# A two-layer graph network on one core: own-weight products ahead of the neighbour sums, and the sums in rounded parts

**Profiler page.** How to read it: one execution, slowest core, us unless ns; L and a number is a source line. 1 busy time by engine, 2 the same in 40 slices (tenths; PEclk the granted TensorE clock), 3 DMA queues, 4 the chain that set the end, 5 groups by cost and what they waited for, 6 DMA issues and landing times.

```text
span 1616.1 us, 18934 instructions
## 1 busy us (share of the span) xinstructions
PE 1475.7 (91%) x7301; PEld 976.5 (60%) x7301; DVE 680.1 (42%) x1242; ACT 370.9 (23%) x612; POOL 463.3 (29%) x449
## 2 busy tenths in 40 slices
PE   5999977999998799999999998999998679998996
PEld 3546744544557587666666744678866476554553
DVE  7422047788525624466666340424252651111110
ACT  2210002212020133344444405102151201000010
POOL 3100021002410121388888818102010121332111
PEclk9999999999999899999999999999999799999998
DMA  6000010004100022111110073003001947999995
GB/s 208 0 0 0 1 54 1 14 14 168 34 5 0 7 90 92 50 25 25 33 33 18 1 164 92 0 1 131 0 1 63 402 148 275 392 384 396 411 409 219
DMA packets 41675, 176.17 MB, mean 109 GB/s; under 512 B 6293, under 2 KB 6879, under 8 KB 39666
## 3 DMA queue, kind: packets, MB, share of 16 engines
q1 hardware_dynamic: 37561, 169.21, 29.2%
q0 software_dynamic: 3712, 5.40, 1.5%
q10 hardware_dynamic: 313, 0.35, 0.1%
HBM read 153.33 MB, written 19.05 MB: 107 GB/s over the span
## 4 chain that ended last, share of the span: by engine, by line
PE 74%; DVE 9%; DMA 8%; SPq 4%; issue 2%; POOL 1%; ACT 1%; another core or an unknown queue 0%; POOLq 0%; DVEq 0%; ACTq 0%
PE psum L1034 8%; PE psum L1025 6%; PE psum L1320 6%; PE psum L1191 5%; PE psum L1566 5%; PE psum L1048 4%; PE psum L1056 4%; SPq L431 4%; DMA arena<-in_w_down 4%; PE psum L1546 4%; PE psum L1306 3%; PE psum L1411 3%; DMA arena<-in_w_in 2%; PE psum L1308 2%; PE psum L1171 2%; PE psum L1180 2%
## 5 line engine op out<-in xcount | busy, mean ns | idle before, releaser
L703 POOL TENSOR_TENSOR arena<-arena 125x420 f32<-125x420 f32 x192 | 178.6, 930 | 28.0 <-ACT arena L933 0.9
L1566 PE MATMUL psum<-arena 128*39 128x512 f32 (+1 forms) x704 | 157.1, 603 | 10.4 <-DMA arena<-in_w_down 8.1
L1860 DVE TENSOR_REDUCE neg_max<-psum 125x1 fp32r<-125x1250 f32 x80 | 116.7, 1459 | 101.0 <-PE psum L1274 53.2
L933 ACT ACTIVATE arena<-psum 125x420 f32<-125x420 f32 x240 | 107.5, 521 | 124.3 <-PE psum L1308 124.3
L1566 PEld LDWEIGHTS psum<-arena 128*39 128x39 f32 (+1 forms) x704 | 52.2, 117 | 109.3 <-issue 104.8
L1025 PE MATMUL psum<-arena 128*128 128x512 f32 (+1 forms) x288 | 103.8, 522 | 3.9 <-DMA arena<-in_w_in 3.2
L1320 PE MATMUL psum<-arena 125*64 125x210 f32 x960 | 102.7, 349 | 0.0
L1546 PEld LDWEIGHTS psum<-arena 128*128 128x128 f32 (+1 forms) x704 | 95.6, 190 | 10.6 <-issue 7.0
L1546 PE MATMUL psum<-arena 128*128 128x156 f32 (+1 forms) x704 | 97.7, 301 | 4.5 <-DVE arena L2072 3.5
L787 POOL DMA_INDIRECT out_x<-arena,idx x32 | 44.9, 1402 | 198.6 <-DMA out_x<-arena,idx 111.0
L1306 PE MATMUL psum<-arena_r 128*125 128x420 f32 x240 | 92.5, 385 | 0.7 <-ACT arena_r L922 0.7
(11 more groups left out here) (372 smaller groups left out, 2458.1 us busy)
## 6 DMA issues: line engine op xcount, KB each, us to landing
arena<-in_w_down SPq DMA_DIRECT2D x96, 768.0 KB, 19.9
arena<-in_w_up SPq DMA_DIRECT2D x32, 682.5 KB, 19.8
arena<-in_w_down SPq DMA_DIRECT2D x32, 512.0 KB
a_spill<-arena SPq DMA_DIRECT2D x1, 5468.8 KB
adj<-a_spill SPq DMA_DIRECT2D x1, 5468.8 KB
bc<-k_dram SPq DMA_DIRECT2D x16, 312.5 KB, 4.2
gw<-in_gw SPq DMA_DIRECT2D x2, 2048.0 KB, 9.1
arena<-in_wkqv SPq DMA_DIRECT2D x1, 3072.0 KB, 18.6
```

The source lines that it names most:

```text
L703: pool.tensor_tensor(SUMS[rnd % 2], SUMS[rnd % 2], PT[s % P_RING], ALU.add).then_inc(sum_added, 1)
L933: act.activation(PT[s % P_RING], ring(step_entry(s))[:, 0:QW], ACT.Exp).then_inc(ring_done, 1)
L1566: ins = pe.matmul(o[64 * j:64 * j + CAP, :], ACTT[g % 2][0:w, f, at:at + CAP], DN[e % 5][0:w, f], start=f == 0, stop=f == FT - 1)
L1860: dve.tensor_reduce(neg_max[:, k:k + 1], max_bank[:, 0:N], AX.X, ALU.max, negate=True).then_inc(max_ready, 1)
```

**Timings so far.**

| | us |
|---|---|
| median of 3 runs | 1616.06 (1613.36 to 1617.21) |
| profiled execution, its own time | 1617.9 |
| its span in the profile | 1616.1 |
| TensorE busy in the span | 1475.7 (91%) |
| VectorE busy | 680.1 (42%) |
| last window copied out, first neighbour product starts | 385.3 |
| transposes of `ffn_t` drained, router starts | 565.1 |

**Task.**

```python
deg = jnp.maximum(segment_sum(jnp.ones(dst.shape), dst, num_segments=1250), 1.0)      # 20000 edges src -> dst
xn = _layernorm(x, axis=-1)
# graph part of layer 0, with xn as its x
h_self = jnp.einsum('nd,od->no', x, W_self)
neigh_sum = segment_sum(x[edge_src], edge_dst, num_segments=n)
neigh_mean = neigh_sum / jnp.maximum(deg, 1.0)[:, None]
h = h_self + jnp.einsum('nd,od->no', neigh_mean, W_neigh) + bias
h = (h - mu) * rsqrt(var + 1e-5) * gamma + beta
# layer 0 around it
x = x + graph(xn, ...) + mix(xn, ...)
x = x + ffn(_layernorm(x), ...)          # 3 candidate attentions, one chosen by a router on the mean
# layer 1: graph part (segment sum, two products with batch norms), mixing part, 32 experts with top-k
```

**Modification.** The own-weight products of all ten tiles (`self`, `self_end`) come first after the last window, drained with the bias into `H`; their parts are rounded on ScalarE and subtracted on GpSimd between the windows. The neighbour sums follow in two float32r passes (`xn_hi`, `xn_lo`) over counts that ScalarE rounds in place, once they are stored to DRAM; the remainder of the heavy counts is gathered and added by one product per chunk. The sums' parts are taken from PSUM without a copy between. The counts are spilled in two parts; degrees go to DRAM as one row of ten parts and come back as ten rows, which TensorE sums. The row maxima are found in four pieces between the drains. The normalisation ahead of `ffn_t` moves from VectorE to ScalarE.

```diff
 ROW = first_of([("mixln1_t", 12), ("edges", 2), ("v", 10), ("xn_t", 12), ("kptv", 4), ("ksum", 1), ("kw", 2),
-                ("y", 20), ("mixln2_t", 12), ("heavy_row", 3), ("heavy_node", 1), ("deg", 1), ("sage", 20),
+                ("y", 20), ("mixln2_t", 12), ("self", 8), ("heavy_row", 3), ("self_end", 2),
+                ("heavy_node", 1), ("deg", 1), ("neigh", TILES),
...
+SELF_ROW = [ROW["self"] + t if t < 8 else ROW["self_end"] + t - 8 for t in range(TILES)]
+SPLIT_COLS = WINDOWS_W1 * WINDOW
+SPILLS = 16 * 7
+N_ALIGNED = -(-N // 8) * 8
+MAX_TILES = (range(0, 3), range(3, 6), range(6, 8), range(8, 10))
...
-        XNT, AGGT = operand("xnt", F32, 2, 0, C, N), operand("aggt", F32, 7, 0, C, N)
+        XNT = operand("xnt", F32, 2, 0, C, N)
         XNT_PARTS = operand("xnt_hi", F32R, 8, 0, C, N), operand("xnt_lo", F32R, 2, 0, C, N)
-        AGGT_PARTS = operand("aggt_hi", F32R, 3, 0, C, N), operand("aggt_lo", F32R, 7, 0, C, N)
+        XN_PARTS = operand("xn_hi", F32R, 8, 0, TILES, D)[0:TOK], operand("xn_lo", F32R, 1, 0, TILES, D)[0:TOK]
+        ADJ0_R = operand("adj0_hi", F32R, 3, 0, TILES, N)[0:TOK]
+        AGG_AT = ((2, 0), (2, 2 * N_ALIGNED), (5, A_LAST + 4), (3, 0))
+        AGG_HI = [operand(f"agg_hi{c}", F32R, slot, at, 1, N)[:, 0] for c, (slot, at) in enumerate(AGG_AT)]
+        AGG_LO = [operand(f"agg_lo{c}", F32R, slot, at + N_ALIGNED, 1, N)[:, 0] for c, (slot, at) in enumerate(AGG_AT)]
+        AGG_PARTS = AGG_HI, AGG_LO
...
+            load("sage", sage_bias, a["sage_bias"].partition_broadcast(TOK))
+            sp.wait_ge(ln_out, 2 * TILES)
+            store_rows(spilled, xn_dram.rearrange("(t p) d -> p t d", p=TOK), XN)
             sp.wait_ge(cols_full, COL["qp"] + 2)
             load("router", WRT, a["w_router"].rearrange("p (k n) -> p k n", k=C))
             for q in range(4):
...
             sp.wait_ge(cols_full, COL["w1"] + 4)
             load("ws", WS, a["ws"].rearrange("p (k n) -> p k n", k=C))
+            spill = a_spill.rearrange("(t p) n -> p t n", p=TOK)
+            sp.wait_ge(win_free, WINDOWS_W1)
+            store_rows(spilled, spill[:, :, 0:SPLIT_COLS], ADJ[:, :, 0:SPLIT_COLS])
             sp.wait_ge(cols_full, COL["w2"] + TILES)
             load("wn", WN, a["wn"].rearrange("p (k n) -> p k n", k=C))
-            sp.wait_ge(cols_free, COL["w2"] + TILES)
-            sp.wait_ge(x_plus, 2 * TILES)
-            load("sage", bc_a, a["sage_bias"].partition_broadcast(TOK))
+            sp.wait_ge(win_free, WINDOWS)
+            sp.dma_start(deg_dram.rearrange("(o t) n -> o t n", o=1), ADJ_OUT[TOK:TOK + 1]).then_inc(spilled, 16)
+            store_rows(spilled, spill[:, :, SPLIT_COLS:N], ADJ[:, :, SPLIT_COLS:N])
+            sp.wait_ge(spilled, SPILLS)
+            load("deg", deg_parts, deg_dram)
+            sp.wait_ge(rows_full, SELF_ROW[-1] + 1)
             load("sage", bc_b, a["sage_gamma"].partition_broadcast(TOK))
             load("sage", bc_c, a["sage_beta"].partition_broadcast(TOK))
-            sp.wait_ge(win_free, WINDOWS)
-            store_rows(spilled, a_spill.rearrange("(t p) n -> p t n", p=TOK), ADJ)
-            sp.wait_ge(rows_full, ROW["sage"] + 20)
+            sp.wait_ge(rows_full, ROW["neigh"] + TILES)
             load("rw1", RW1, a["r_w1"].rearrange("p (k n) -> p k n", k=C))
             sp.wait_ge(sel_ready, 1)
-            sp.wait_ge(spilled, 32)
...
+            for c in range(C):
+                pool.wait_ge(x_hi, c + 1)
+                pool.tensor_tensor(XNT_PARTS[1][:, c], XNT[:, c], XNT_PARTS[0][:, c].bitcast(F32), ALU.subtract).then_inc(x_lo, 1)
+            for c in range(C):
+                pool.wait_ge(ws_hi, c + 1)
+                pool.tensor_tensor(WS_LO[:, c], WS[:, c], WS_HI[c].bitcast(F32), ALU.subtract).then_inc(ws_lo, 1)
+            pool.wait_ge(rows_free, ROW["heavy_node"] + 1)
+            pool.wait_ge(spilled, SPILLS)
+            for dst, table in ((heavy_counts, a_spill), (heavy_x0, xn_dram)):
+                pool.indirect_dma_start(
+                    out=dst, out_offset=None, in_=table,
+                    in_offset=bass.IndirectOffsetOnAxis(ap=heavy_idx[:], axis=0)).then_inc(heavy_gathered, 16)
             pool.wait_ge(loads["sage"], 3 * 16)
             pool.wait_ge(cols_free, COL["w2"] + TILES)
             for t in range(TILES):
                 pool.tensor_tensor(X[:, t], X[:, t], bc_c, ALU.add).then_inc(x_plus, 1)
...
             for i in range(2):
                 pool.wait_ge(wn_hi, i + 1)
                 ks = slice(2 * i, 2 * i + 2)
                 pool.tensor_tensor(WN_PARTS[1][:, ks], WN[:, ks], WN_PARTS[0][:, ks].bitcast(F32), ALU.subtract).then_inc(wn_lo, 1)
-            for g in range(3):
+            for g, (lo, hi) in enumerate(GROUPS):
                 rstd("sage", g)
-                rstd("ffn", g)
+                pool.wait_ge(ln_mv, LN_TILES["ffn", g])
+                pool.tensor_scalar(ln_rs[:, lo:hi], ln_mv_t[:, lo:hi, 1], LN_EPS, None, ALU.add).then_inc(ln_eps, 1)
+                pool.wait_ge(ln_eps, LN_NUMBER["ffn", g] + 1)
+                done(pool.tensor_tensor(ln_rs[:, lo:hi], ln_rs[:, lo:hi], minus_half[:, lo:hi], ALU.pow))
+                done(pool.tensor_tensor(ln_nm[:, lo:hi], ln_mv_t[:, lo:hi, 0], ln_rs[:, lo:hi], ALU.mult))
+                pool.tensor_scalar(ln_nm[:, lo:hi], ln_nm[:, lo:hi], -1.0, None, ALU.mult).then_inc(ln_rstd, 1)
             pool.wait_ge(sel_ready, 1)
             for c in range(C):
...
-            def drain_turned(stage, dst, affine=None, sums=None):
+            def drain_turned(stage, dst, affine=None, sums=None, ahead_of_last=None):
                 n = ROW[stage]
                 for g, (lo, hi) in enumerate(GROUPS):
+                    if g == 1 and ahead_of_last:
+                        ahead_of_last()
...
+            act.wait_ge(rows_free, ROW["xn_t"] + 12)
             for w in range(WINDOWS_W1, WINDOWS):
                 drain_window(w)
...
+                c = w - WINDOWS_W1
+                if c < C:
+                    act.activation(XNT_PARTS[0][:, c], XNT[:, c], ACT.Copy).then_inc(x_hi, 1)
+                elif c < 2 * C:
+                    act.wait_ge(loads["ws"], 16)
+                    act.activation(WS_HI[c - C], WS[:, c - C], ACT.Copy).then_inc(ws_hi, 1)
+            act.wait_ge(spilled, SPILLS)
+            act.wait_ge(heavy_found, 1)
+            for t in range(TILES):
+                act.activation(ADJ0_R[:, t], ADJ[:, t], ACT.Copy).then_inc(adj_hi, 1)
+            act.wait_ge(rows_full, SELF_ROW[-1] + 1)
+            for t in range(TILES):
+                act.activation(XN_PARTS[0][:, t], XN[:, t], ACT.Copy).then_inc(xn_hi, 1)
+            act.wait_ge(heavy_gathered, 32)
+            act.activation(heavy_hi_counts[:], heavy_counts, ACT.Copy).then_inc(heavy_hi, 1)
+            act.activation(heavy_x0_parts, heavy_x0, ACT.Copy).then_inc(heavy_hi, 1)
             act.wait_ge(loads["wn"], 16)
...
+            for i in range(2):
+                act.activation(WN_PARTS[0][:, 2 * i:2 * i + 2], WN[:, 2 * i:2 * i + 2], ACT.Copy).then_inc(wn_hi, 1)
+            for m in range(C):
+                act.wait_ge(cols_full, COL["agg0"] + m + 1)
+                for lo, hi in CHUNKS if m == C - 1 else [(0, N)]:
+                    act.activation(AGG_HI[m][:, lo:hi], col_psum(COL["agg0"] + m)[:, lo:hi], ACT.Copy).then_inc(agg_hi, 1)
+            def normalise_ffn(g):
+                act.wait_ge(ln_rstd, LN_NUMBER["ffn", g] + 1)
+                for t in range(*GROUPS[g]):
+                    act.activation(XL[:, t], X[:, t], ACT.Identity, scale=ln_rs[:, t:t + 1],
+                                   bias=ln_nm[:, t:t + 1]).then_inc(ln_out, 1)
+            normalise_ffn(0)
+            normalise_ffn(1)
+            drain_turned("ffn_t", XLT, sums=part_sum, ahead_of_last=lambda: normalise_ffn(2))
             act.wait_ge(rows_free, ROW["ffn_t"] + 12)
             for c in range(C):
...
             pe.wait_ge(win_free, WINDOWS)
...
+            pe.wait_ge(x_lo, C)
+            pe.wait_ge(ws_lo, C)
+            for t in range(TILES):
+                o = open_row(SELF_ROW[t])
+                for i, (x_part, w_part) in enumerate(SPLIT_PASSES):
+                    for c in range(C):
+                        ins = pe.matmul(o[0:TOK, :], XNT_PARTS[x_part][:, c, tok(t)], WS_LO[:, c] if w_part else WS_HI[c],
+                                        start=i == 0 and c == 0, stop=i == 2 and c == C - 1)
+                ins.then_inc(rows_full, 1)
+                if t == 7:
                     pe.wait_ge(heavy_found, 1)
                     for i, (lo, hi) in enumerate(GROUPS):
                         o = open_row(ROW["heavy_row"] + i)
-                        for t in range(lo, hi):
-                            ins = pe.matmul(o[0:1, (t - lo) * TOK:(t - lo + 1) * TOK], row_max[:, t:t + 1],
+                        for k in range(lo, hi):
+                            ins = pe.matmul(o[0:1, (k - lo) * TOK:(k - lo + 1) * TOK], row_max[:, k:k + 1],
```

(156 more changed lines are left out.)

23 lines of the change are left out of this document (6 added, 17 removed).

**After the run.** Run time went down by 1.3%.

The changed kernel takes 1595.08 us (median of 4 runs, 1588.63 to 1597.78) against 1615.39 us (1613.36 to 1617.21, 4 runs) of the kernel before: ratio 0.987, 95% interval 0.9854 to 0.9886. That is 20 us less, faster as forecast, but 3 us above the upper end of the range and only 55% of the 37 us that were predicted.

A forecast was written before the change was run, and what follows sets the result against it. TensorE was taken to set the pace from last window to router, VectorE in two parts; about 141 us there against 179.8, 39 less, with 2 given back for contention, gave 1579 us, range 1569 to 1592.

The forecast's parts named there:

- The main cause of the gain: Last window to router: float32 sums (84.6 us) and 12.2 us behind them removed, two float32r passes added; 39 us less.
- this stretch at 141: Last window to router: own products, sums and neighbour products together take about 141 us against 179.8.
- Nothing but 2 us for contention: Of the 39 us gained between last window and router, 2 are given back for contention between GpSimd and VectorE.
- the strongest way to a slower kernel: Moved roundings and subtractions slow one-hots, late transfers, lowered TensorE clock: together over 42 us, about 1622; slower had chance 0.03.
- The second failed step: Neighbour products to router: TensorE needs 26 us, VectorE about 38; with group waits, last normalisation and drained rows, 54.
- The own-weight products: After the last window: about 26 us of TensorE, but 36 with maxima, drains and heavy search on VectorE.
- The late spill that had been feared: Before the sums: rounding the counts fits beneath the own products if the spill lands within about 20 us.
- The sums were sized at 48.5 us: Neighbour sums after the own products: 105,000 columns in float32r, corrections included, take about 48.5 us, ending near 85.
- The 1.5 us set aside for the last block's parts: Between the sums and the neighbour products: parts of the last block take 1.5 us.

**Why the prediction was right in its direction and wrong in its size.**

**The main cause of the gain was right.** Summing the neighbours in two float32r passes, with the own-weight products ahead, cut the time from the last window to the router from 179.9 to 149.7 us. The sums took 51.4 us with their corrections where the float32 ones took 84.6 (87.1 with 20 small products between them), and the 12.3 us of copying and splitting behind them are gone: 48.0 us saved. Of these, 17.8 went back, for the own-weight products and the rest up to the router took 36.7 + 61.6 us as two stages, where they took 80.5 as one. These are the same stages read before and after; no run put the float32 sums back alone. The kernel went from 1615.4 to 1595.1 us. The forecast was 1579, with this stretch at 141.

**"Nothing but 2 us for contention": the failed step.** It was said that the GpSimd subtractions moved between the windows would cost about 2 us, though VectorE was busy 26.54 of 32 us there; more was named only as the strongest way to a slower kernel. Eight subtractions made eight one-hots last as long as they did (2.89 us beside 2.82, in place of 0.25). VectorE was 14.2 us busier, half of it came through to TensorE, and the window stage took 129.3 us in place of 122.1. With these subtractions cut to 8 columns, and the own-weight products reading the rounded parts in place of the remainders, the stage took 122.1 us and the kernel 1584.9, against 1592.5 for a kernel with them on the same chip. This is the Trainium skill's "SBUF — State Buffer", section "Who interferes with whom": a VectorE `tensor_scalar` in a two-port mode and a GpSimd instruction contend for a shared port pair, and the loser fully blocks for the whole instruction. The trace agrees: 2.89 beside 2.82 and 1.29 beside 1.32 us, on 16-bit `tensor_scalar`; it does not name the mode. The page has the rule for VectorE instructions with two SBUF inputs too, beside a GpSimd instruction that reads SBUF: VectorE's ten subtractions of the rows' remainders, at the start of the sums, took 0.69 us at the median and up to 1.79, the long ones beside GpSimd's additions. TensorE did not wait for these.

**The second failed step: the stretch from the neighbour products to the router was sized at 54 us (54.5 in the rounded sum of 141) and took 61.6.** VectorE's work was added up, and TensorE's 26 us were taken to run beneath it. They could not: two PSUM banks hold two tiles, so the eighth tile waited for VectorE to come back from normalising the first group, and TensorE, idle for 5.8 us, then computed it at half clock, 5.50 us where 2.80 is normal, with VectorE waiting in turn. Filling that idle stretch with unread products brought the router 3.0 us nearer, letting VectorE drain one more tile before that normalisation 3.2, both together 4.5. Draining two before the second normalisation as well gave only 0.4, for it then waited for the last two tiles, 7.95 us at a clock that was partly down. Each of these is one profile, and the same stage with the same instructions took 59.9 us in the run without the GpSimd subtractions, 1.1 us of it because the clock came back earlier: of the 7.1 us, 1.7 vary by themselves, and how much of the 3.0, 3.2 and 4.5 is the edits' is known no closer than that. The 2.6 us that are left above 54.5 with both changes were not taken apart. The Trainium skill's "TensorE: Matmul & The Clock Gate", Part 1, says that TensorE's default is the lower clock and activity releases it; the rows agree, with 0.50 granted behind the idle stretch and the same 12 products in 5.50 or 2.80 us.

**The own-weight products (36 us predicted, 36.7 measured) were right**, with the maxima and the heavy search sharing VectorE, and the counts rounded in time: the first tile's sums started as soon as the own products, and the sum of the degrees behind them, were done. The late spill that had been feared did not come.

**The sums were sized at 48.5 us and took 51.4.** The four corrections took 0.76 each and not the 0.58 of a share by columns, 0.7 us in all. The first 90 products took 19.05 us where the later ones ran 60 in 11.65, a pace that gives 17.5: the clock was down in part of them (0.62 granted between 436 and 440 us), and 19.05 or 19.06 stands in all seven profiles. The 1.5 us set aside for the last block's parts did not show, so the neighbour products began 88.1 us after the last window, against 86.5.

**Two terms were in no sum.** The windows began 5.5 us late, and the part behind the router was 5.4 us shorter; in this pair they cancel, and that is luck. The late start is not the new store of rows: without it the windows still began at 268.6. In the seven profiles of the changed kernel and its six variants, whose code up to there differs in nothing but that store, the windows began anywhere from 265.4 to 268.7, with the first large products starting at 28.2 to 29.8 us and taking 33.8 or 35.3 to 35.5. So 3.3 us of it are scatter. The other 2.2 stay open: the seven took 38.9 us or more for the last stretch before the windows where the kernel before took 37.8, and only one profile of that kernel exists. The part behind the router has the same instructions in all eight profiles. It took 1043.1 to 1047.7 us in the seven and 1050.9 in the one of the kernel before. One stretch of 216 products in it took 43.4 to 43.6 us in five of the eight and 41.95 in three, the changed kernel's among them: scatter. And where the first experts' rows are gathered, the kernel before alone has a wait of 3.9 us in its chain, put down to another core or an unknown queue; whether that is chance stays open.

In sum, by spans: 37 us forecast, less 5.5 (late start), 7.2 (subtractions between the windows), 1.6 (sums and parts) and 7.1 (neighbour products to router), plus the 2 already given back and 5.4 from behind the router, is 23.0; 22.9 was measured by spans, 20.3 by medians. (For a slower kernel the forecast asked for over 42 us of mishaps; by its own sum, 37 would have done.)

**What to carry to other kernels.**

Before moving elementwise work on two SBUF inputs to GpSimd "beneath" another stage, look at what VectorE does there: where it runs short 16-bit `tensor_scalar` instructions with little idle time between (26.54 of 32 us busy here), charge VectorE the whole duration of each GpSimd instruction. Here eight of them, 16.7 us together, made VectorE 14.2 us busier and the stage 7.2 us longer, though VectorE had been idle for 31 of its 122 us. When a product stage is drained by an engine that also does other long work, draw up the order tile by tile with the number of PSUM banks, not the sums of both engines; and give TensorE's first products after an idle stretch more time (12 products took 4.38 or 5.50 us behind 5.8 idle us, 2.80 with the stretch filled). Before crediting an edit with 1 or 2 us of a stage, look at the same stage in a run that left it alone.

**What the runs showed of the hardware that had not been expected.**

- All eight blocked one-hots were those of 125 columns; the trace puts each one's start within 0.25 us of its subtraction's. The blocked time stands in the profile as busy time of the blocked instruction, not as a wait: VectorE's busy time in the window stage rose from 90.81 to 105.01 us with the same instructions, and only a maximum beside a median (253 and 2892 ns) betrays it.
- A correction with 40 rows takes no less than a full product: 3 products in 0.76 us over chunks of 512, 512 and 226 columns, where 60 products of 125 rows in the same chunks took 11.65, that is 0.58 for 3.
- Runs of one code differed by 3 us in their first 268 us: by the granted clock of the first large products (1.00 or 0.95, 1.6 us) and of the row products about 225 us, and by the start of the former (28.2 to 29.8 us).
- One stage with the same instructions took 59.9 or 61.6 us, with the clock back after part of 12 products or only after all of them.
